# Graph layer on one core: columns of the re-loaded regions dealt to tiles by eights

### Which function is being tuned?

```python
# x: (8192, 128) f32, adj: (8192, 8192) f32, symmetric pattern, W_in, W_out: (128, 128) f32
h = jnp.maximum(_layernorm(x, axis=-1), 0.0)
deg_in = jnp.sum(adj, axis=1, keepdims=True)
deg_out = jnp.sum(adj.T, axis=1, keepdims=True)
x = x + (adj / where(deg_in > 0, deg_in, 1)) @ h @ W_in \
      + (adj.T / where(deg_out > 0, deg_out, 1)) @ h @ W_out
```

### Which lines change?

Tile m of a quad region now takes the columns m, m + 8, m + 16, ... of each 256-column run instead of 32 adjacent ones. A VectorE transpose reads `squares` with a stride of 8 elements (32 bytes) instead of 1. Partition p of the region's 8 tiles then stands for 8 adjacent rows of `x`, so each quad chunk of `x`, `h`, `y` and the output is one DMA of 256 KB in 2 KB pieces. `acc2` holds quad regions in plain column order: the copies and adds into it lose their permuted view, and the projection reads it with a stride of 8. As chunk and `acc2` columns no longer match, the outputs of the first chunk of a region are staged in other buffers (`out1_sb`, a slot of `plain_nat`), with a semaphore of their own; outputs of the last chunks are written over their `y` tiles. The loads of `adj` and all arithmetic are the same.

```diff
--- before.py
+++ after.py
@@ -98,9 +98,13 @@
     EARLY = list(FINISHED_IN.values())
     TAIL = [c for c in CHUNKS if c not in EARLY and c != KEPT]
     FINISH_ORDER = EARLY + TAIL + [KEPT]
+
+    STAGED = [c for c in EARLY if c[0] == "quad" and c[1] % 2 == 0]
     assert D == P and PANELS == BLOCKS and UNITS % RING == 0 and PLAINS % BUFS == 0 and QUADS % BUFS == 0
     assert CHUNKS[0] == ("plain", 0) and PLAIN_REGIONS[0] == 0 and PLAIN_REGIONS[-1] == N // REGION - 1
     assert len(TAIL) <= RING - 1
+    assert all(c in TAIL or c not in FINISH_ORDER[:FINISH_ORDER.index(("quad", c[1] - 1))]
+               for c in FINISH_ORDER if c[0] == "quad" and c[1] % 2 == 1)
 
     adj_panels = adj.rearrange("(n p q) j -> n p q j", p=P, q=Q)
     adj_squares = adj.rearrange("(n b r q) j -> n r q b j", b=Q, r=S, q=Q)
@@ -121,10 +125,14 @@
 
         return 2 * (PLAIN_REGIONS if plain(chunk) else QUAD_REGIONS)[chunk[1] // 2] + chunk[1] % 2
 
-    def quad_rows(rows_of, chunk, a):
+    def quad_rows(rows_of, chunk):
 
         region, half = QUAD_REGIONS[chunk[1] // 2], chunk[1] % 2
-        return rows_of.rearrange("(g a m s) d -> g a s m d", a=Q, m=2 * Q, s=S)[region, a][:, Q * half:Q * half + Q, :]
+        return rows_of.rearrange("(g p h q) d -> g h p (q d)", p=P, h=2, q=Q)[region, half]
+
+    def chunk_rows(rows_of, chunk):
+
+        return panel_rows(rows_of, block_of(chunk)) if plain(chunk) else quad_rows(rows_of, chunk)
 
     def flat(tiles):
 
@@ -133,10 +141,6 @@
     def place(chunk):
 
         return Q * chunk[1] + (0 if plain(chunk) else PLAIN_TILES)
-
-    def transfers(chunk):
-
-        return 1 if plain(chunk) else Q
 
     ctx = ExitStack()
     with ctx:
@@ -202,6 +206,7 @@
         y_stored = sem("y_stored")
         y_loaded = [sem(f"y_loaded{n}") for n in range(BUFS + len(TAIL))]
         out_stored = sem("out_stored")
+        staged_stored = sem("staged_stored")
         ident_zeroed = sem("ident_zeroed")
         ident_ready = sem("ident_ready")
         last_zeroed = sem("last_zeroed")
@@ -270,7 +275,7 @@
 
         def h_count(chunk):
 
-            return max(CHUNKS.index(c) for c in whole(chunk)) + 1
+            return CHUNKS.index(chunk) + 1
 
         def y_tile(chunk):
 
@@ -282,7 +287,13 @@
 
         def out_tile(chunk):
 
-            return rows[:, :, :] if chunk == KEPT else x_sb[:, place(chunk):place(chunk) + Q, :]
+            if chunk == KEPT or chunk in TAIL:
+                return y_tile(chunk)
+            if chunk in STAGED[:-1]:
+                return flat_tiles(out1_sb[:, :])
+            if chunk in STAGED:
+                return flat_tiles(plain_nat[:, PLAINS % BUFS, len(TAIL), :])
+            return x_sb[:, place(chunk):place(chunk) + Q, :]
 
         def y_sem(chunk):
 
@@ -291,23 +302,16 @@
         def y_transfers(chunk):
 
             turn = FINISH_ORDER.index(chunk)
-            return sum(transfers(c) for c in FINISH_ORDER[:turn + 1] if c != KEPT and y_sem(c) is y_sem(chunk))
+            return sum(1 for c in FINISH_ORDER[:turn + 1] if c != KEPT and y_sem(c) is y_sem(chunk))
 
         def kept_tiles(b):
 
-            chunk = ROW_ORDER[b]
-            first = P * place(whole(chunk)[0])
-            if plain(chunk):
-                return acc2[:, first:first + BW]
-            half = chunk[1] % 2
-            region = acc2[:, first:first + REGION].rearrange("p (m a s) -> p a m s", a=Q, s=S)
-            return region[:, 2 * half:2 * half + 2]
-
-        def as_kept(b, bank):
-
-            if plain(ROW_ORDER[b]):
-                return bank[:, :]
-            return bank[:, :].rearrange("p (a m s) -> p a m s", a=2, s=S)
+            first = P * place(ROW_ORDER[b])
+            return acc2[:, first:first + BW]
+
+        def flat_tiles(columns):
+
+            return columns.rearrange("p (q d) -> p q d", d=D)
 
 
         @block.sync
@@ -315,11 +319,7 @@
             def load_x(g):
                 for chunk in CHUNKS[X_GROUPS[g][0]:X_GROUPS[g][1]]:
                     tiles = x_sb[:, place(chunk):place(chunk) + Q, :]
-                    if plain(chunk):
-                        sp.dma_start(flat(tiles), panel_rows(x, block_of(chunk))).then_inc(x_loaded[g], 16)
-                    else:
-                        for a in range(Q):
-                            sp.dma_start(tiles[S * a:S * a + S], quad_rows(x, chunk, a)).then_inc(x_loaded[g], 16)
+                    sp.dma_start(flat(tiles), chunk_rows(x, chunk)).then_inc(x_loaded[g], 16)
 
             def store_h(c):
 
@@ -328,18 +328,14 @@
                 sp.wait_ge(h_done, c + 1)
                 for half, rows_of in ((h_hi, h_hi_rows), (h_lo, h_lo_rows)):
                     tiles = half[:, Q * c:Q * c + Q, :].bitcast(F32)
-                    if plain(chunk):
-                        sp.dma_start(panel_rows(rows_of, block_of(chunk)), flat(tiles)).then_inc(stored, 16)
-                    else:
-                        for a in range(Q):
-                            sp.dma_start(quad_rows(rows_of, chunk, a), tiles[S * a:S * a + S]).then_inc(stored, 16)
+                    sp.dma_start(chunk_rows(rows_of, chunk), flat(tiles)).then_inc(stored, 16)
 
             def load_hp(p):
 
                 if p == 1:
                     sp.wait_ge(first_hp_stored, 16 * 2)
                 if p == 2:
-                    sp.wait_ge(h_stored, 16 * 2 * (sum(transfers(c) for c in CHUNKS) - 1))
+                    sp.wait_ge(h_stored, 16 * 2 * (BLOCKS - 1))
                 wait(sp, row_used, UNITS * (p - 1))
                 for half, rows_of in ((hp_hi, h_hi_rows), (hp_lo, h_lo_rows)):
                     sp.dma_start(flat(half[:, p % 2].bitcast(F32)), panel_rows(rows_of, p)).then_inc(hp_loaded[p % 2], 16)
@@ -469,10 +465,11 @@
                 if bank is proj:
 
                     wait(pe, cols_added, min(turn, len(EARLY)))
-                tiles = acc2[:, P * place(chunk):P * place(chunk) + BW]
-                tiles = tiles.rearrange("p (k c) -> p c k" if plain(chunk) else "p (c k) -> p c k", c=Q)
+                first, chunks = P * place(whole(chunk)[0]), len(whole(chunk))
+                tiles = acc2[:, first:first + BW * chunks].rearrange("p (k c) -> p c k", c=Q * chunks)
+                first_tile = 0 if plain(chunk) else Q * (chunk[1] % 2)
                 for q in range(Q):
-                    last = nc.tensor.matmul(bank[:, P * q:P * q + P], tiles[:, q, :], w_out_sb[:, :],
+                    last = nc.tensor.matmul(bank[:, P * q:P * q + P], tiles[:, first_tile + q, :], w_out_sb[:, :],
                                             start=True, stop=True)
                 last.then_inc(cols_projected, 1)
 
@@ -573,21 +570,13 @@
 
                     act.wait_ge(row_used, UNITS * LAST)
                 act.wait_ge(y_stored, 16 * (block_of(chunk) + 1))
-                if plain(chunk):
-                    act.dma_start(flat(y_tile(chunk)), panel_rows(y_rows, block_of(chunk))).then_inc(y_sem(chunk), 16)
-                else:
-                    for a in range(Q):
-                        act.dma_start(y_tile(chunk)[S * a:S * a + S], quad_rows(y_rows, chunk, a)
-                                      ).then_inc(y_sem(chunk), 16)
+                act.dma_start(flat(y_tile(chunk)), chunk_rows(y_rows, chunk)).then_inc(y_sem(chunk), 16)
 
             def store_out(chunk):
 
                 act.wait_ge(cols_added, FINISH_ORDER.index(chunk) + 1)
-                if plain(chunk):
-                    act.dma_start(panel_rows(out, block_of(chunk)), flat(out_tile(chunk))).then_inc(out_stored, 16)
-                else:
-                    for a in range(Q):
-                        act.dma_start(quad_rows(out, chunk, a), out_tile(chunk)[S * a:S * a + S]).then_inc(out_stored, 16)
+                stored = staged_stored if chunk in STAGED else out_stored
+                act.dma_start(chunk_rows(out, chunk), flat(out_tile(chunk))).then_inc(stored, 16)
 
             def store_last():
 
@@ -610,13 +599,15 @@
 
                 act.wait_ge(row_used, Q * b + Q)
                 act.wait_ge(h_done, h_count(ROW_ORDER[b]))
-                nc.scalar.activation(kept_tiles(b), as_kept(b, out2[b % 2]), ACT.Copy).then_inc(acc2_added, 1)
+                nc.scalar.activation(kept_tiles(b), out2[b % 2][:, :], ACT.Copy).then_inc(acc2_added, 1)
 
             def copy_out1(p):
 
                 act.wait_ge(col_used, UNITS * p + UNITS)
 
                 wait(act, rows_projected, p)
+                if p == LAST:
+                    act.wait_ge(staged_stored, 16 * (len(STAGED) - 1))
                 nc.scalar.activation(out1_sb[:, :], out1[:, :], ACT.Copy).then_inc(out1_copied, 1)
 
             def split_units(p, half, last=False):
@@ -685,7 +676,8 @@
             for chunk in EARLY[-1:] + TAIL:
                 store_out(chunk)
             store_last()
-            act.wait_ge(out_stored, 16 * sum(transfers(c) for c in CHUNKS))
+            act.wait_ge(out_stored, 16 * (BLOCKS - len(STAGED)))
```

(15 more changed lines are left out.)

### What did one profiled run look like?

The page is one execution under the profiler, slowest core; times in us unless marked ns, Lnnn a source line. Parts: engine busy times, 40 slices in busy tenths (PEclk is TensorE's granted clock), DMA queues, the critical chain, the costliest instruction groups (busy, mean ns, idle before and its releaser), DMA issues.

```text
span 1702.3 us, 27861 instructions
## 1 busy us (share of the span) xinstructions
PE 1647.5 (97%) x7936; PEld 1404.7 (83%) x7936; DVE 1332.6 (78%) x2362; ACT 1290.2 (76%) x4152; POOL 1317.8 (77%) x1094
## 2 busy tenths in 40 slices
PE   4889999999999999999999999999999999999997
PEld 3667888888888888888888888888888888888876
DVE  6998777787777877777787878777787777877775
ACT  4777877777777777777777778777777777777663
POOL 3667888888788787888878788787878878787774
PEclk9999999999999999999999999999999999999998
DMA  9999999999899989999898999989899998999983
GB/s 286 302 299 288 317 275 280 280 289 297 252 310 266 292 261 297 294 272 289 264 305 266 289 291 265 289 272 290 282 276 302 269 285 271 290 288 270 291 253 106
DMA packets 361691, 474.94 MB, mean 279 GB/s; under 512 B 29249, under 2 KB 218945, under 8 KB 361537
## 3 DMA queue, kind: packets, MB, share of 16 engines
q1 hardware_dynamic: 343680, 456.76, 89.4%
q10 hardware_dynamic: 17856, 16.39, 3.2%
HBM read 456.52 MB, written 16.52 MB: 278 GB/s over the span
## 4 chain that ended last, share of the span: by engine, by line
PE 90%; DVE 4%; issue 2%; ACTq 1%; ACT 1%; SPq 1%; POOL 1%; DMA 0%; DVEq 0%
PE out L531 13%; PE out L533 13%; PE out L532 13%; PE col_t L446 9%; PE out2b L509 7%; PE out2b L515 7%; PE out2b L512 7%; PE out2a L509 7%; PE out2a L515 6%; PE out2a L512 6%; DVE acc L740 2%; ACTq L580 1%; PE proj L460 1%; DVE col_t L858 1%; PE proj L475 1%
## 5 line engine op out<-in xcount | busy, mean ns | idle before, releaser
L413 POOL TENSOR_TENSOR row_lo<-quad_nat,row_hi 128x512 fp32r<-128x512 f32 x640 | 817.4, 1302 | 233.3 <-ACT row_hi L634 232.9
L874 DVE TENSOR_TENSOR col_lo<-col_t,col_hi 128x512 fp32r<-128x512 f32 x1024 | 698.8, 682 | 349.9 <-ACT col_hi L644 347.9
L644 ACT ACTIVATE col_hi<-col_t 128x512 fp32r<-128x512 f32 x1024 | 608.1, 594 | 345.2 <-PE col_t L446 316.8
L413 POOL TENSOR_TENSOR row_lo<-plain_nat,row_hi 128x512 fp32r<-128x512 f32 x384 | 492.2, 1303 | 136.3 <-ACT row_hi L634 136.3
L531 PE MATMUL out<-col_hi,h_hi 128*128 128x512 f32 x1024 | 437.9, 428 | 27.6 <-DVE col_lo L874 23.5
L858 DVE STREAM_TRANSPOSE col_t<-squares 128x512 f32<-128x512 f32 x640 | 456.1, 713 | 5.9 <-DMA squares<-in_adj 5.9
L446 PE MATMUL col_t<-ident,plain_nat 128*128 128x128 f32 x1536 | 418.1, 273 | 9.6 <-DMA plain_nat<-in_adj 9.6
L634 ACT ACTIVATE row_hi<-quad_nat 128x512 fp32r<-128x512 f32 x640 | 400.9, 626 | 24.7 <-PE out2a L515 10.2
L533 PE MATMUL out<-col_hi,h_lo 128*128 128x512 f32 x1024 | 406.3, 397 | 0.0
L532 PE MATMUL out<-col_lo,h_hi 128*128 128x512 f32 x1024 | 400.3, 391 | 0.0
L446 PEld LDWEIGHTS col_t<-ident,plain_nat 128*128 128x128 f32 x1536 | 305.5, 199 | 24.1 <-issue 9.5
(11 more groups left out here) (68 smaller groups left out, 1292.9 us busy)
## 6 DMA issues: line engine op xcount, KB each, us to landing
squares<-in_adj SPq DMA_DIRECT2D x1280, 128.0 KB, 4.3
quad_nat<-in_adj SPq DMA_DIRECT2D x160, 1024.0 KB, 6.9
plain_nat<-in_adj SPq DMA_DIRECT2D x96, 1024.0 KB, 8.4
rows<-in_x ACTq DMA_DIRECT2D x16, 256.0 KB, 3.5
hp_hi<-h_hi_rows SPq DMA_DIRECT2D x15, 256.0 KB, 3.5
hp_lo<-h_lo_rows SPq DMA_DIRECT2D x15, 256.0 KB, 4.4
y_rows<-rows ACTq DMA_DIRECT2D x15, 256.0 KB, 4.2
acc<-in_x SPq DMA_DIRECT2D x40, 64.0 KB, 4.9
```

What stands on the lines that cost most here:

```text
L413: nc.gpsimd.tensor_tensor(row_lo[:, k % RING, :], row_tile(k), row_hi[:, k % RING, :].bitcast(F32), ALU.subtract).then_inc(row_lo_done, 1)
L644: nc.scalar.activation(col_hi[:, slot, :], col_t[k % RING][:, :], ACT.Copy, accum_out=colsum[:, t, half:half + 1]).then_inc(col_hi_done, 1)
L874: nc.vector.tensor_tensor(col_lo[:, slot, :], col_t[k % RING][:, :], col_hi[:, slot, :].bitcast(F32), ALU.subtract).then_inc(col_lo_done, 1)
```

### What were the times without the change?

| | |
|---|---|
| time, median of 3 (lowest to highest) | 1707.98 us (1705.29 to 1709.82) |
| the profiled execution: its time, its span | 1704.13 us, 1702.3 us |
| TensorE matmuls / weight loads busy | 1647.5 us (97%) / 1404.7 us (83%) |
| VectorE, ScalarE, GpSimd busy | 1332.6 (78%), 1290.2 (76%), 1317.8 us (77%) |
| chain that ended last | PE 90%, DVE 4%, issue 2%, ACTq 1% |
| DMA | 474.94 MB at 279 GB/s; 361691 packets, of them 29249 under 512 B by the page's classes |

### What did the forecast say?

TensorE was taken as the bound for most of the span (97% busy), so gains could come only from the two ends. Terms there summed to about 11 us, the stride counted as free: 1697 us, range 1689 to 1735.

### Faster or slower?

Change in run time: +1.2%.

The kernel after takes 1729.37 us (median of 4, 1728.25 to 1730.32) against 1708.58 us: slower by 1.24% (ratio 1.0124, 95% interval 1.0107 to 1.0142), 20.8 us. The forecast was 1697 us.

What follows compares the result with a forecast made beforehand.

Steps and rivals of the forecast that it cites:

- VectorE waits 349.9 us, so the stride is free or absorbed: All 640 transposes: reading at a 32-byte stride costs nothing, since VectorE waits 349.9 us for ScalarE.
- The other side: VectorE transposes: strided reads at twice 713 ns add 456 us against 370 idle, about 1790 us; slower given 0.27 overall.
- Half as much again: VectorE transposes: 228 us more work makes units with transpose and subtraction late now and then, about 1725 us.
- About 11 us back from the transfers: First and last panels: fewer DMA issues by ScalarE and SyncE give back about 11 us in sum.
- The largest term: Before the last block: ScalarE issues 3 y loads instead of 12, 9 x 0.45 = 4 us back.
- projections at the lower clock: Last panel: projection matmuls now taking 0.43 us instead of 0.24 give back 2 us more.
- The blocks ahead of that stretch: Last panel: 6 store and load issues one block earlier, about 2.5 us; smaller holds in earlier blocks, 1 to 2 us.
- The 2 us forecast for the start: Start: 3 to 6 fewer SyncE issues of 0.6 us ahead of the first squares give 2 us.

### Why was the prediction wrong?

**Main cause.** The kernel is slower because its VectorE transposes now read elements 32 bytes apart (1195 ns each instead of 713), and because VectorE had next to no idle time in the first of the 16 panels of 512 rows, where it makes `h` as well. With adjacent columns put back in the transposes and nothing else, the kernel took 1704.15 us instead of 1729.37; with the strided read as the only change to the kernel before it took 1738.92 us instead of 1708.77. The kernel after with adjacent columns in the first panel only took 1712.33, and with the stride in the first panel only 1723.34 us: 17 to 19 us of the 25 lie in that panel.

**"VectorE waits 349.9 us, so the stride is free or absorbed": the step that failed.** The forecast took a wait summed over the whole span as slack for every stage, and so put the cost of the stride at nothing. In the middle panels it was slack: VectorE's work rose from 939 to 1152 us of 1200, and a panel grew by only 0.5 us, 6.7 us over 14 panels. In the first panel VectorE was busy 119 of 126 us. Forty transposes at 0.45 us more are 18 us of work, and the low half of `h` took 5.7 us more (1252 instead of 845 ns each), against 7 us of idle time; the panel ended at 170.1 us instead of 148.7. That VectorE makes `h` there was known; how full it was there was not looked at. The longer `h` instruction showed up in the three kernels with strided transposes in the first panel (1181 to 1185 ns mean) and in none of those with adjacent ones (825 to 888), so it comes with the stride. The timelines point to a wait as the way: behind a longer transpose it starts 0.1 us after a subtraction of GpSimd has begun (1.26 us) instead of 0.3 us ahead of it, and takes 1.70 us instead of 0.66. Before and after alike, an `h` instruction that starts during such a subtraction ends about 0.55 us after it. That the one waits for the other is read from these times; no run took GpSimd's work away.

**The price of the stride.** The other side was priced at 1.5 and 2 times the 713 ns; measured were 1195 ns, 1.68 times. In a kernel whose stride changes from panel to panel a transpose took 717 ns at strides of 1 and 2 elements, 1110 at 4 and 1201 at 8. Half as much again had been put at 1725 us, near the 1729 that came, but as a less likely case, and by tiles that run late now and then over the whole kernel rather than by the first panel: that nearness is luck. That a strided read can cost was to be seen in the trace of the kernel before, though on TensorE: 8 weight loads took 1.94 us at a stride of 4 elements and 1.08 us from adjacent columns. The Trainium skill, "SBUF — State Buffer", in the note on SBUF cachelines, says that accesses need two hits in a 16-byte line to run at full bandwidth. By that rule 4-byte elements are free up to a stride of 2 and not at 4, and this is what the transposes show, apart from the 91 ns more at 8 than at 4. The same note puts the free stride for fp32 at 4; here 4 elements cost 393 ns more, and the measurement decides.

**"About 11 us back from the transfers": nearly right in size, in part in the wrong place.** With the transfers and buffers of the change alone the kernel took 1699.51 us, 9.3 under before (the terms of the forecast add up to 11.5 to 12.5 us). The traces show the gain in the last panel, 142.0 to 132.2 us: 7 us less idle time of TensorE and 3 us less work, at a granted clock of 0.99 instead of 0.96.

The largest term was 4 us for 3 y loads instead of 12 before the last block, in a stop of the matmuls read as 1679.1 to 1687.2 us, with 2 us more for projections at the lower clock. These times are where the chain of waits leaves TensorE and comes back to it. The matmuls themselves went on to 1682.6 us, and the pause was 4.6 us:

```profile
1682.23 0.39 PE L533 MATMUL out<-col_hi,h_lo 128*128 128x512 f32 x1
1687.23 0.80 PE L509 MATMUL out2b<-row_hi,hp_hi 128*128 128x512 f32 x1 [4.61 <-POOL row_lo L413]
```

With the transfers alone the stretch from the last ordinary matmuls to the end went from 23.2 to 19.3 us, 3.9 us where those two terms make 6. The 12 loads had partly hidden a chain of GpSimd work for three chunks, behind which TensorE waits for 2.3 us in this kernel:

```profile
1688.97 3.68 PE L472 MATMUL col_t<-w_out_sb,acc 128*128 128x128 f32 x16 [2.26 <-DVE acc L784]
```

The blocks ahead of that stretch gave 5.9 us (118.8 to 112.9), where 3.5 to 4.5 had been counted. The 2 us forecast for the start did not show. The issue of the first region's loads did end 1.9 us earlier in the kernel after (11.7 instead of 13.6 us), but the data landed at 21.5 instead of 19.0 us: the chain of waits has 9.80 us of waiting for that transfer where it had 5.43.

**A term that the sum left out.** The projection reads its weights out of the accumulator at a stride of 8 instead of adjacent for 10 of the 16 chunks of 512 columns. The median weight load rose from 192 to 330 ns and TensorE's work in the last panel by 8.4 us. The kernel that differs from the one with the transfers alone only in this took 4.6 us more (1704.15 against 1699.51), half of the gain from the transfers; the last panels of these two traces are 6.9 us apart, and the first panel's scatter of 8 us hides which is nearer.

Put on one after the other, the parts are: transfers -9.3, strided projection +4.6, strided transposes +25.2, together 20.6 us before rounding, from 1708.77 to 1729.37. That they add up is no test, as each is measured from the kernel of the step before it. In another order the transposes cost more: put into the kernel before, with its small transfers, 30.2 us.

### What carries over to other kernels?

A change that makes DMAs contiguous can move the scatter somewhere else, as here; price the on-chip reads that take it over, here every instruction that got a larger inner stride, the weight loads included. And charge added work to an engine stage by stage: an engine idle for a fifth of the span can be full in one panel, and the panel with 40 of the 640 longer instructions carried two thirds to three quarters of their cost. An instruction that gets longer also shifts those behind it, and here that set VectorE waiting on GpSimd.

### What was not expected of the hardware?

- A 128x512 fp32 transpose on VectorE, SBUF to PSUM: 717 ns at strides of 1 and 2 elements, 1110 at 4, 1201 at 8.
- A 128x128 fp32 weight load on TensorE: 192 ns from adjacent columns, 330 at a stride of 8; eight of them 1.08 us from adjacent columns, 1.94 at a stride of 4 and 1.98 at 8.
- A subtraction of 128x512 on VectorE that makes the low half of `h` took 0.66 us when it started ahead of GpSimd's subtraction and 1.70 us when it started 0.11 us behind it.
- A cost that grows when another burden is present: in the last panel the stride of the transposes added 9.9 us beside the 64 KB transfers and 0.4 us beside those of 256 KB. No run shows why.
